# Two attention layers on one core: scores of batches 0 and 1 in other PSUM banks, with a new order of loads, casts and maxima

### What does this kernel compute?

```python
# layer 0: emb = x (8, 256, 128), latent = ctx (8, 512, 64)
q = einsum('bte,ef->btf', emb, Wq) + bq
k = einsum('bml,le->bme', latent, Wk) + bk
v = einsum('bml,le->bme', latent, Wv) + bv
w = softmax(einsum('bte,bme->btm', q, k) * 128 ** -0.5, axis=1)
x = einsum('btm,bme->bte', w, v) + emb
x = (x - mean(x)) * rsqrt(var(x) + 1e-6) * gamma + beta
# layer 1: query = x, key = ctx
Q, K, V = x @ Wq1 + bq1, ctx @ Wk1 + bk1, ctx @ Wv1 + bv1
attended = softmax(Q @ K.T * 128 ** -0.5, axis=-1) @ V
out = x + attended @ Wo + bo
```

### What was edited?

The loads on the sync queue are put in another order and one of them is split in two. The four score chunks of batch 0 go to four different banks, those of batch 1 to the two banks of `S1`. For batch 0 the maximum and the exponential go chunk by chunk (`max0_0`, `exp0_0`), and batch 1's scores no longer wait for batch 0's exponentials, while batch 2's wait for batch 0's alone. The small products of layer 1's weights, which use `S1`, come after batch 1's exponentials. On GpSimd `low_cT` goes ahead of `residual1`, and that of batch 1 ahead of that of batch 0. On ScalarE and VectorE casts change their place: the `cT_hl` cast of batch 3 goes to VectorE, that of batch 5 behind the first normalisation on ScalarE, and the copies of the weights one step later. On VectorE `norm` goes ahead of `variance`, and the order around the first maxima and residuals of `g0` changes. The diff, cut to its core:

```diff
-LOADS = [(0, 1), (1, 2), (2, 3), (3, 4), (4, 6), (6, 8)]
+LOADS = [(0, 1), (1, 2), (2, 3), (3, 4), (4, 5), (5, 6), (6, 8)]
...
+        S0_0 = [S0A[:, 0:T], bank4[:, 0:T], S0B[:, 0:T], bank5[:, 0:T]]
+        S0_1 = [S1[:, c // 2, (c % 2) * T:(c % 2 + 1) * T] for c in range(NM)]
+
+        def s0_chunk(b, c):
+
+            return S0_0[c] if b == 0 else S0_1[c] if b == 1 else S0[:, c]
...
             load_scores(1)
-            load_values(0)
             load_scores(2)
+            load_context(0)
             sp.dma_start(wv0_sb[:, :], wv0).then_inc(small_in, 16)
-            load_values(1)
+            load_scores(3)
+            load_context(1)
+            load_x(0)
             sp.dma_start(pb[:, :], packB).then_inc(pb_in, 16)
-            load_scores(3)
+            load_scores(4)
+            load_context(2)
+            load_x(1)
             sp.dma_start(res_sb[:, :, :], residual).then_inc(res_in, 16)
-            load_values(2)
-            load_scores(4)
-            load_values(3)
             load_scores(5)
-            load_values(4)
-            load_values(5)
+            load_context(3)
+            load_x(2)
+            load_context(4)
+            load_x(3)
+            load_scores(6)
+            load_x(4)
+            load_context(5)
+            load_x(5)
+            load_context(6)
+            load_x(6)
...
-            for i in range(-4, B + 5):
+            low_cT(1)
+            low_cT(0)
+            for i in range(0, B + 5):
                 if_batch(divide_ctx, i, 0)
                 if_batch(invert_std, i - 2)
                 if_batch(divide_ctx, i, 1)
+                if_batch(low_cT, i + 2)
                 if_batch(residual1, i - 4)
-                if_batch(low_cT, i + 2)
                 if i == 1:
                     pool.wait_ge(res_in, 16)
                     pool.tensor_tensor(shift_bc[:, :], res_sb[:, 1], res_sb[:, 2], ALU.add).then_inc(shift_bc_ready, 1)
                 if i == 2:
-                    cast_cT_h1(5)
+                    cast_cT_h1(6)
                 if i == 3:
-                    cast_cT_hl(5)
+                    cast_cT_hl(6)
...
             def prepare_products():
+                pe.wait_ge(w0_ready[1], 2)
...
             def mm_s0(b, h):
-                if b >= 1:
+
+                if b == 2:
+                    pe.wait_ge(w0_ready[0], 1)
+                    pe.wait_ge(w0_ready[1], 1)
+                if b >= 3:
                     pe.wait_ge(w0_ready[h], b)
-                if b < FP:
+                if b == 0:
                     pe.wait_ge(g0_f_ready, b + 1)
                     pe.wait_ge(cT_in[load_of(b)], 16)
-                    if b == 0:
-                        pe.wait_ge(bias_rows, 1)
-                    for c in range(2 * h, 2 * h + 2):
-                        last = t.matmul(S0[:, c], ctxT_sb[:, b * M + c * P:b * M + (c + 1) * P], g0_f[:, :], start=True, stop=True)
-                    last.then_inc(s0_mm[h], 1)
+                    pe.wait_ge(bias_rows, 1)
+                    for c, done in ((2 * h, s0_first[h]), (2 * h + 1, s0_mm[h])):
+                        t.matmul(s0_chunk(0, c), ctxT_sb[:, c * P:(c + 1) * P], g0_f[:, :], start=True, stop=True).then_inc(done, 1)
                     return
                 pe.wait_ge(g0_ready, b + 1 - FP)
                 if b == 1:
                     pe.wait_ge(bias_rows, 2)
                 if b == 3:
                     pe.wait_ge(bias_rows_late, 2)
-                pe.wait_ge(cT_ready, b + 1)
+                pe.wait_ge(cT_ready, 1 if b == 1 else b + 1)
+                if b == 3:
+                    pe.wait_ge(cT_r, 2)
+                elif b < EARLY:
+                    pe.wait_ge(cT_ra, b if b < 3 else b - 1)
                 if b < EARLY:
-                    pe.wait_ge(cT_ra, b)
                     pe.wait_ge(cT_r1, b + 1)
                 else:
                     pe.wait_ge(cT_hl_cast[load_of(b)], 16)
                     pe.wait_ge(cT_h1_cast[load_of(b)], 16)
                 for c in range(2 * h, 2 * h + 2):
-                    t.matmul(S0[:, c], cT_hl[:, b, c * P:(c + 1) * P], g0_hh[:, b % 2], start=True, stop=False)
-                    last = t.matmul(S0[:, c], cT_h1[:, b, c * P:(c + 1) * P], g0_lq[:, b % 2], start=False, stop=True)
+                    t.matmul(s0_chunk(b, c), cT_hl[:, b, c * P:(c + 1) * P], g0_hh[:, b % 2], start=True, stop=False)
+                    last = t.matmul(s0_chunk(b, c), cT_h1[:, b, c * P:(c + 1) * P], g0_lq[:, b % 2], start=False, stop=True)
                 last.then_inc(s0_mm[h], 1)
...
                 if b == 0:
+                    pe.wait_ge(prep_dve, PREPARED)
+                if b == 0 and n == 0:
                     pe.wait_ge(prep_act, 3)
                     pe.wait_ge(prep_dve, ADDED)
                 if b < FP:
-                    pe.wait_ge(cT_ready, b + 1)
+                    pe.wait_ge(cT_ready, 2)
...
-                if i == 2:
-                    prepare_products()
                 if i == 3:
                     prepare_values()
                 if_batch(mm_y, i - 2)
@@ -574,6 +601,8 @@
                 if_batch(mm_rT, i - 1, 0)
                 if_batch(mm_rT, i - 1, 1)
                 if_batch(mm_w1T, i - 5, 1)
+                if i == 2:
+                    prepare_products()
...
+            def exp0_0(c):
+
+                h, second = c // 2, c % 2
+                act.wait_ge((nmax0_first[h], nmax0_ready[h])[second], 1)
+                last = a.activation(w0[:, 0, c], s0_chunk(0, c), ACT.Exp, bias=nmax0[:, 0, c:c + 1], accum_out=z0[:, 0, c:c + 1])
+                if second:
+                    last.then_inc(w0_ready[h], 1)
...
             for i in range(-3, B + 4):
                 if_batch(norm, i - 2, 1)
                 if i == 2:
+                    round_cT_hl(5)
+                if i == 3:
                     copy_weights()
+                if i == -2:
+                    round_cT_hl(1)
                 if_batch(round_g0, i + 3)
                 if i == -2:
-                    round_cT_hl(1)
+                    exp0_0(0)
                     repeat_g0(1)
+                    exp0_0(1)
+                    exp0_0(2)
+                    exp0_0(3)
+                if i == -1:
+                    round_cT_hl(2)
+                    repeat_g0(2)
                 if_batch(copy_r1T, i - 5)
                 if_batch(copy_w1T, i - 4)
                 if_batch(copy_ynT, i - 2)
-                if_batch(exp0, i + 2, 0)
+                if i > -2:
+                    if_batch(exp0, i + 2, 0)
                 if_batch(exp1, i - 3, 1)
                 if_batch(round_g1, i - 2)
                 if_batch(exp1, i - 3, 0)
-                if i + 3 > 1:
+                if i > -1:
                     if_batch(repeat_g0, i + 3)
-                if_batch(exp0, i + 2, 1)
-                if 2 <= i + 4 < EARLY:
-                    round_cT_hl(i + 4)
+                if i > -2:
+                    if_batch(exp0, i + 2, 1)
+                if i == 0:
+                    round_cT_hl(4)
...
+                scores = S1[:, h].rearrange("p (c t) -> p c t", c=2) if b == 1 else S0[:, 2 * h:2 * h + 2]
+                v.tensor_reduce(nmax0[:, b % 2, 2 * h:2 * h + 2], scores, AX.X, ALU.max,
                                 negate=True).then_inc(nmax0_ready[h], 1)
+
+            def max0_0(h, second):
+
+                c = 2 * h + second
+                dve.wait_ge((s0_first[h], s0_mm[h])[second], 1)
+                v.tensor_reduce(nmax0[:, 0, c:c + 1], s0_chunk(0, c), AX.X, ALU.max,
+                                negate=True).then_inc((nmax0_first[h], nmax0_ready[h])[second], 1)
...
             for i in range(-1, B + 6):
                 if_batch(repeat_g1, i - 6)
+                if_batch(norm, i - 5, 0)
                 if_batch(variance, i - 4)
                 if i == 5:
                     scale_bias()
                 if_batch(copy_rT, i - 3)
-                if_batch(norm, i - 5, 0)
                 if_batch(invert_z1, i - 7)
-                if_batch(max0, i - 1, 0)
+                if i == 3:
+                    round_cT_hl(3)
+                if i > 1:
+                    if_batch(max0, i - 1, 0)
                 if_batch(copy_w1T, i - 7)
-                if_batch(invert_z0, i - 2, 1)
+                if i > 2:
+                    if_batch(invert_z0, i - 2, 1)
                 if_batch(max1, i - 6, 1)
                 if i < B + 5:
                     if_batch(write_out, i - 8)
-                if i > 1:
+                if i == 5:
+                    add_bias_rows()
+                if i > 2:
                     if_batch(low_g0, i)
                 if i == 4:
-                    round_cT_h1(5)
-                if i == 3:
                     scale_weights()
                 if_batch(max1, i - 6, 0)
                 if i == B + 5:
                     write_out(5)
-                if_batch(max0, i - 1, 1)
+                if i == 2:
+                    invert_z0(0, 1)
```

(44 more changed lines are left out.)

### Where does the old version spend its time?

How to read it: one execution, slowest core, us unless ns; L and a number is a source line. 1 busy time by engine, 2 the same in 40 slices (tenths; PEclk the granted TensorE clock), 3 DMA queues, 4 the chain that set the end, 5 groups by cost and what they waited for, 6 DMA issues and landing times.

```text
span 76.2 us, 1721 instructions
## 1 busy us (share of the span) xinstructions
PE 70.7 (93%) x434; PEld 51.7 (68%) x434; DVE 60.8 (80%) x180; ACT 55.7 (73%) x161; POOL 43.7 (57%) x84
## 2 busy tenths in 40 slices
PE   4999789999989969999999999999999989999970
PEld 3757474978758638688569947856976758486940
DVE  4456868599988899999968995976988988797640
ACT  3316899999999967999995987475278694939420
POOL 5938339386998949967964745652830890510200
DMA  0798889999934040000000020020002020100222
GB/s 11 241 256 243 223 245 311 181 266 182 322 101 131 0 138 4 0 0 0 0 0 9 0 69 0 0 69 4 0 14 63 0 73 0 46 23 0 77 69 69
DMA packets 5943, 6.55 MB, mean 86 GB/s; under 512 B 621, under 2 KB 4526, under 8 KB 5934
## 3 DMA queue, kind: packets, MB, share of 16 engines
q1 hardware_dynamic: 5550, 5.72, 28.5%
q0 software_dynamic: 160, 0.52, 2.3%
q10 hardware_dynamic: 224, 0.20, 0.8%
HBM read 5.39 MB, written 1.05 MB: 85 GB/s over the span
## 4 chain that ended last, share of the span: by engine, by line
PE 66%; ACT 16%; DVE 8%; issue 6%; DVEq 0%; ACTq 0%
PE WT L459 10%; PE WT L511 10%; PE bank L477 8%; PE S L445 5%; PE S L446 5%; PE S L347 4%; PE bank L432 4%; ACT w L621 4%; ACT w L619 4%; PE bank L535 4%; ACT g_hh L611 3%; PE bank L382 3%; PE WT L523 3%; ACT cT_hl L659 3%; DVE nmax L759 3%
## 5 line engine op out<-in xcount | busy, mean ns | idle before, releaser
L511 PE MATMUL WT<-w,ctxz 128*65 128x256 f32 x64 | 15.3, 381 | 0.0
L511 PEld LDWEIGHTS WT<-w,ctxz 128*65 128x65 f32 x64 | 8.4, 137 | 5.2 <-issue 1.2
L759 DVE TENSOR_REDUCE nmax<-S 128x2 f32<-128x512 f32 x16 | 10.9, 682 | 1.0 <-PE S L412 0.8
L273 POOL TENSOR_TENSOR ctxz<-ctx_sb,rz 128x130 f32<-128x130 f32 x16 | 7.2, 449 | 7.4 <-DVE rz L766 7.2
L639 ACT ACTIVATE w<-S,nmax 128x512 f32<-128x512 f32 x16 | 11.0, 687 | 0.2 <-DVE nmax L792 0.2
L792 DVE TENSOR_REDUCE nmax<-S 128x1 f32<-128x512 f32 x16 | 10.8, 677 | 0.2 <-PE S L446 0.2
L264 POOL TENSOR_TENSOR cT_hl<-ctxT_sb,cT_h 64x512 fp32r<-64x512 f32 x8 | 10.1, 1264 | 1.6 <-DVE cT_h L843 1.6
L646 ACT ACTIVATE w1T<-WT 128x512 f32<-128x512 f32 x8 | 4.8, 597 | 8.3 <-PE WT L459 8.3
L302 POOL TENSOR_TENSOR x1b<-x1g,bias_bc 128x256 f32<-128x256 f32 x8 | 5.8, 726 | 7.8 <-DVE o_sb L815 7.5
L459 PE MATMUL WT<-ident,w 128*128 128x128 f32 x64 | 9.7, 276 | 0.0
L411 PE MATMUL S<-g_hh,cT_hl 128*128 128x256 f32 x28 | 8.7, 332 | 1.0 <-ACT w L621 0.7
(11 more groups left out here) (99 smaller groups left out, 165.0 us busy)
## 6 DMA issues: line engine op xcount, KB each, us to landing
out<-o_sb SPq DMA_DIRECT2D x7, 128.0 KB, 1.8
ctx_sb<-in_ctx SPq DMA_DIRECT2D x4, 130.0 KB, 4.0
ctx_sb<-in_ctx SPq DMA_DIRECT2D x2, 260.0 KB, 8.8
xT_sb<-in_xT SPq DMA_DIRECT2D x4, 128.0 KB, 3.6
x_sb<-in_xr SPq DMA_DIRECT2D x4, 128.0 KB, 4.0
xT_sb<-in_xT SPq DMA_DIRECT2D x2, 256.0 KB, 6.8
ctxT_sb<-in_ctxT SPq DMA_DIRECT2D x2, 256.0 KB, 7.8
x_sb<-in_xr SPq DMA_DIRECT2D x2, 256.0 KB, 8.9
```

What stands on the lines that cost most here:

```text
L511: last = t.matmul(RT, ctxz[:, b % 2, c], w0[:, b % 2, c], start=(c == 0), stop=(c == NM - 1))
L759: v.tensor_reduce(nmax0[:, b % 2, 2 * h:2 * h + 2], S0[:, 2 * h:2 * h + 2], AX.X, ALU.max, negate=True).then_inc(nmax0_ready[h], 1)
```

### How long did it take before?

| | before |
|---|---|
| median of 3 runs | 77.89 us (77.45 to 81.54) |
| the profiled execution's own time | 78.09 us |
| its span | 76.2 us |
| TensorE busy (matmul) | 70.7 us, 93% |
| VectorE busy | 60.8 us, 80% |
| ScalarE busy | 55.7 us, 73% |
| GpSimd busy | 43.7 us, 57% |
| chain that ended last, by engine | TensorE 66%, ScalarE 16%, VectorE 8%, issue 6% |

### What did the forecast say?

ScalarE was taken to pace the start and TensorE to be the limit from about 29 us; 0.8 + 0.6 + 0.6 us, with a little for the normalisation, made 2.1 us, so 75.8 us, range 74.0 to 77.6.

### What happened to the run time?

The kernel needs nearly the same time, 0.44% less.

The changed kernel takes 77.33 us, median of 20 runs, beside 77.62 us for the kernel before (20 runs). The ratio is 0.9956, with a 95% interval of 0.9936 to 0.9975: faster by 0.44%, that is 0.34 us (0.0044 x 77.6), where 75.8 us, a gain of 2.1 us, had been forecast. The ratio leaves out executions that ran in a slower state of the chip (80.30 us is one), so it isn't quite that of the two medians.

The account below looks back on a forecast made before the run.

Parts of the forecast that it names:

- first maxima by chunk, ahead of the residual: Batch 0's start: one chunk per maximum, run before batch 1's residual, brings ScalarE's first exponential about 0.8 us earlier.
- scores of batch 1 in other banks: Batch 2's scores no longer wait for batch 1's exponentials: 0.4 to 0.8 us of small gaps go, 0.6 in the sum.
- cast of batch 3 to VectorE, of batch 5 later: ScalarE before the first normalisation: two casts of 0.63 us leave, normalisation 1.3 us earlier, 0.6 us of it kept.
- normalisation earlier: A little for the earlier normalisation, taking the sum from 2.0 to 2.1 us.
- ScalarE paced the start: Before about 29 us ScalarE sets the pace, busy 4.83 of 5.00 us between 15 and 20 us.
- an earlier end of the start passes through to the end: A gain at the start reaches the kernel's end nearly whole, because the later stage is full of TensorE work.
- VectorE gets 0.4 us more in the casts: VectorE's added cast work of 0.4 us, which the prediction did not see on the chain.
- the 0.6 us "for good": The lasting part of the 1.3 us by which moving two casts on ScalarE brings the first normalisation forward.
- the earlier normalisation gives a little: The earlier normalisation adds a little, bringing the total gain from 2.0 to 2.1 us.
- the loads stay ahead of use: Loads should arrive before the engines need them; no size was given.
- The forecast's other side: VectorE stalls in program order on residuals waiting for ScalarE or on late data: about 79.5 us; slower given chance 0.09.

### Why was the prediction wrong?

The main cause: the change moves work off ScalarE, which had paced the first 30 us, and onto VectorE, where the forecast took it to be free. It wasn't. Two of the parts that were to help, the cast of batch 3 moved to VectorE and the normalisation moved ahead in VectorE's program order, cost time there. With both put back, and all else of the change kept, the kernel took 76.44 us (0.9828 of the kernel before, 0.9769 to 0.9887); with them it took 77.33 us (0.9956, 0.9936 to 0.9975). So these two parts take back 0.99 us of a gain of 1.33 us.

The forecast's terms, beside what undoing each alone in the changed kernel cost (a minus: it became faster; after ± the half-width worked out from the intervals):

| part of the change | forecast gain | measured by undoing it |
|---|---|---|
| first maxima by chunk, ahead of the residual | 0.8 us | 1.39 us (±0.50) |
| scores of batch 1 in other banks | 0.6 us | 0.34 us (±0.25) |
| cast of batch 3 to VectorE, of batch 5 later | 0.6 us | -0.48 us (±0.32; batch 3 alone) |
| normalisation earlier | 0.1 us | -0.42 us (±0.30) |
| all | 2.1 us | 0.34 us (±0.15; the change itself) |

- That ScalarE paced the start, and that an earlier first exponential is worth its time, was right. Counted from ScalarE's first instruction on `g0`, the first exponential comes 0.82 us earlier after the change, where 0.8 us had been worked out. That the two agree is in part luck: before the change ScalarE stood for only 0.23 us waiting for the first maximum, and a maximum of one chunk takes 0.42 us and not half of 0.69 us; a large part of the 0.82 us is ScalarE's cast of `g_hh` (0.41 us), which the change also moved behind the first exponential and which the forecast left out. With the first maximum put back behind the residual the kernel became 1.39 us slower, of which 0.91 us show between `g0` and the first exponential.
- That an earlier end of the start passes through to the end was nearly right. Between the profiled executions, TensorE's second set of layer 1 transposes comes 1.14 us earlier (33.97 to 32.83 us) and VectorE's last output 0.94 us earlier (73.80 to 72.86 us); about two thirds of that lie in the two executions themselves, since the one of before was 0.47 us above its median and the one after 0.20 us below.
- The step that failed is that "VectorE gets 0.4 us more in the casts", put down as not on the chain, and with it the 0.6 us "for good". After the change the moved cast (12.89 us, 0.42 us) stands on the chain that ended last, and VectorE's share of that chain went from 8% to 27%. Room in the busy share didn't help: between 10 and 15 us, where the cast came to lie, VectorE was busy for only 3.43 of the 5.00 us before the change. Putting that one cast back on ScalarE, at 0.63 us of ScalarE's time, made the kernel 0.48 us faster.
- Most of what VectorE lost by it is no work at all. After the change VectorE's casts of batches 4 and 5 take 1.10 and 0.84 us in place of 0.40 and 0.44 us, and each ends 0.29 us after an instruction of GpSimd that ran beside it. Two runs show that it is GpSimd: with its subtractions cut to 8 of 512 columns the casts took 0.40 and 0.39 us and the kernel 76.73 us (0.9884, 0.9856 to 0.9912); with the casts moved to times at which GpSimd did nothing long, and nothing left out, they took 0.42 and 0.49 us and the kernel 76.88 us (0.9908, 0.9873 to 0.9943, which overlaps the changed kernel's interval). The Trainium skill, page "SBUF — State Buffer", section "Who interferes with whom", states that a VectorE copy or cast in a mode that uses two port pairs and a GpSimd instruction exclude each other: "Whoever issues first gets the shared pair for the whole instruction; the other **fully blocks** (not throttle)." The trace agrees that one stands until the other is done, with both ends 0.29 us behind GpSimd's. It differs in the order, since the cast that began at 15.41 us also waited for a GpSimd instruction that began at 15.78 us. No row says which mode these casts ran in.
- That the earlier normalisation gives a little was wrong in its sign. The normalisation of ScalarE's half did come earlier, by 1.07 us counted from `g0`. But on VectorE the other half now runs ahead of the copy that TensorE needs for its next transposes, and TensorE stood for 0.83 us before them at 32 us. With the order put back that wait was gone, and the kernel took 77.00 us (0.9902, 0.9868 to 0.9935). The normalisation itself is 0.34 us of this; ahead of it VectorE's cast of `g_hh` took 0.85 us beside GpSimd in place of 0.29 us. With the cast of batch 3 alone put back on ScalarE it took 0.28 us, and TensorE's wait was 0.55 us. So the two losses meet at this place, and part of the 0.48 us is probably gained here, though no run separates it.
- That the loads stay ahead of use didn't quite hold. In the profiled execution after the change ScalarE stood for 0.42 us for the context of batch 1, which landed at 5.84 us, and that load is 5% of the chain. With both parts put back ScalarE didn't wait for it. What it costs wasn't tried.
- The forecast's other side, that VectorE stalls in its program order, is what happened, though on GpSimd and not on residuals or late data, and at a smaller size than the 79.5 us given to it: it took back about 1 us of the gain and not all of it.
- Open: the four measured terms make 0.83 us (1.39 + 0.34 - 0.48 - 0.42) and the change gave 0.34 us. The 0.49 us between them are no more than the half-width of the first term alone, and with the 0.91 us that the trace shows of that term the sum would be 0.35 us, which may be chance. The parts that weren't tried alone are the order of the loads, GpSimd's subtraction ahead of the residuals, the later copies of the weights and the cast of batch 5. Whether the two losses on VectorE are wholly separate is open too: each alone is worth 0.48 and 0.42 us, both together 0.99 us (±0.48).

### What carries over to other kernels?

Before work is moved off the engine that paces a stage, follow the program order of the engine that gets it, and not its busy share: VectorE was busy for 3.43 of 5.00 us where the moved cast came to lie, and that one cast of 0.42 us still made the kernel 0.48 us slower. On VectorE and GpSimd look at when they run, too: the same cast took 0.40 us where GpSimd stood still as it began and up to 1.10 us where GpSimd was at work, so a move of a few tenths can bring them onto each other or apart. Such a wait has no idle time in the profile; it shows as the same shape of cast with several lengths. It costs only where something waits for it: the kernel before had one as well (a cast of 1.07 us at 5.93 us), after which VectorE stood for another 0.40 us anyway. And a step brought forward in an engine's program order pushes back all that it passes; look at who waits for that.

### What did the runs show of the hardware that was not expected?

- A cast on VectorE that waits for GpSimd isn't always served next. In the changed kernel the cast of 15.41 us waited through GpSimd's subtraction (to 15.81 us) and through the following GpSimd instruction (15.78 to 16.22 us) and ended at 16.51 us. The cast of `g_hh` that began at 30.52 us waited through one GpSimd instruction alone (30.50 to 31.22 us) and ended at 31.37 us, though GpSimd's next one began at 31.18 us. GpSimd's spans in a profile are rough, and no run here shows what decides between the two. VectorE's addition from PSUM at 15.00 us, beside the same subtraction, took its usual 0.41 us.
- TensorE's first two full products took 1.17 and 1.06 us in the profiled execution before and 0.60 and 0.67 us in the one after, at a granted clock of 1.00 in both. In the profiled execution of the kernel with both parts put back they took 1.06 and 1.09 us, and it was yet the fastest kernel of all, so this doesn't explain the result. No run here shows what decides it.
